# Decoder layer on one core: the input weights loaded in two halves, products of zeros ahead of the first projection, and ScalarE's first queue put in another order

## The chip, the cores and the metric

The kernel runs on one core of one Trainium2 chip. The metric is the device time of one execution in microseconds (us). An execution of the kernel before was also profiled; all positions in a trace are us from the start of its span.

## What is computed

One decoder layer in float32 on x of 4 x 1024 tokens with 256 features and a context of 4 x 154 tokens: a gated linear recurrence, an alignment by dynamic time warping, a linear map in the frequency domain, with a residual and a layer norm behind each. The change concerns only the start of the recurrence:

```python
xz = jnp.einsum('btd,ed->bte', x, Win)
xi, z = jnp.split(xz, 2, axis=-1)
log_lam = -C * softplus(omega) * sigmoid(jnp.einsum('bti,ji->btj', xi, Wl) + bl)
v = jnp.einsum('bti,ji->btj', xi, Wv) + bv
...                                  # a recurrence of 1024 steps in t gives h
return jnp.einsum('bti,di->btd', jax.nn.silu(z) * h, Wout)
```

Of the 1024 rows of `Win` the first 512 give xi and the last 512 give z. The kernel does not compute l = xi Wl and v = xi Wv in two steps: it first multiplies the weights themselves (the composite, `Wl Win_x` and `Wv Win_x`, 256 x 512 each), and then takes l and v from x directly.

## The kernel before, in words

The program is a row of blocks: `recurrence_block`, a block that runs only for unusual data (skipped here), `project_and_distance_block`, `alignment_block`, `output_block`. The engines (TensorE, VectorE, ScalarE, GpSimd and SyncE, which issues the loads) have a queue each, written out by hand; the order in a queue is the order in the code, and semaphores tie them together.

`recurrence_block` works through time in 8 groups of 128 steps. For each group TensorE makes four kinds of projections, z, l, v and x (this last is xi), of 4 channel blocks `c` each. `project` makes one block: two products of 128 x 128 weights by 128 x 512 moving columns (one for each half `k` of the 256 features), summed in PSUM bank `PJ[c]`. A float32 product of 512 columns stands as two records in the trace. ScalarE then empties the bank (`evac_z` with Silu into HG, `evac_l` with Sigmoid into lam, `evac_v` into V, Copy into X), and VectorE scans and multiplies what it gets. A bank is used by all kinds in turn, so the next kind waits until the bank is emptied.

The prologue, before the loop over groups, does the following.

- SyncE issues the loads in the order: all of `win_t` (transposed `Win`, 1024 KB, semaphore `ld["in"]`), two of x for group 0, `win_x` and `wlv` (the operands of the composite, 512 and 2048 KB, kept in HG for the time being, semaphore `ld["w"]`), four small tables (`ld["small"]`), x for group 1, and the output weights.
- TensorE makes z of group 0 (16 records at L182), then the composite (4 banks, 32 records at L281), then l of group 0 and three blocks of v.
- ScalarE has an exponential and a logarithm for the decay rate (`sp`, L365 and L367, behind the small tables), then four copies of the composite from PSUM into `wc` (L400, semaphore `s_wce`), then the four `evac_z` of group 0 (L373), then the four `evac_l` (L378).
- VectorE sets tiles to constants (L501), computes `slope`, and waits for lam.

The order is held by these waits. l's first product waits for all four copies, and for its bank to be emptied of z:

```python
te.wait_ge(s_wce, 4)
te.wait_ge(s_const, 9)
for c in range(CT):
    project("l", 0, 0, c)
```

Of the kernel before, what the change touches and what calls it, by code (L numbers as in the profile page):

```python
# [6 lines left out]
ACT = mybir.ActivationFunctionType  # L7
AX = mybir.AxisListType
F32 = mybir.dt.float32
BF16 = mybir.dt.bfloat16  # L10
I32 = mybir.dt.int32

P = 128
B, T, D = 4, 1024, 256
DI = 512
KD = D // P
CT = DI // P
L = 32
# [14 lines left out]
NI = T // P  # L33
NT = B * NI
EARLY_TILES = 10
P0_AT, Q_AT, GRAM_AT, LEVEL_AT = 0, (4, 8, 13), 20, 23

# [5 lines left out]
def load_tokens(sp, dram, X1, i):  # L44

    return sp.dma_start(X1[:, i * B:(i + 1) * B, :], dram["x_tok"].rearrange("(b i p) d -> p i b d", b=B, p=P)[:, i])

def recurrence_block(nc, dram, HG, X1, ahead, cst):
# [8 lines left out]
    with ExitStack() as ctx:  # L58
        def sb(name, shape, dt=F32):
            return ctx.enter_context(nc.sbuf_tensor(name, shape, dt))  # L60

        def sem(name):
            return ctx.enter_context(nc.semaphore(name))
# [3 lines left out]
        GR, TI, CQ, CP = bank[4:8]  # L67
# [6 lines left out]
        win_t = homes[2].rearrange("p (k n) -> p k n", k=KD)  # L74
        bias = cst["bias"]
        tri = cst["tri"]
        lam = [sb(f"lam{i}", [P, SEG, L1]) for i in range(2)]
        S = sb("S", [P, SEG, L1])
# [5 lines left out]
        keep = sb("keep", [P, CB, L1])  # L84
        E = sb("E", [P, CB, L1])
# [4 lines left out]
        w = [sb(f"w{i}", [P, NCH]) for i in range(2)]  # L90
# [4 lines left out]
        Sd = sb("Sd", [P, NCH, B, L])  # L95
        qs = sb("qs", [P, 1])
        tab = sb("tab", [P, 3])
        idle = sb("idle", [P, L], BF16)
        rng = sb("rng", [P, 2])
        sp = sb("sp", [P, 8, CT])  # L100
        st = sb("a_st", [P, 2, 6])
        mv = sb("a_mv", [P, EARLY_TILES, 2])
        sd = sb("a_sd", [P, EARLY_TILES])
        rs = sb("a_rs", [P, EARLY_TILES])
        nm = sb("a_nm", [P, EARLY_TILES])
        slope = cst["slope"]
        HGf = HG[:, :, :, :].rearrange("p c b t -> p (c b t)")
        wlv = HGf[:, 0:2 * CT * DI].rearrange("p (w i j) -> p w i j", w=2, i=CT)
        win_x = HGf[:, 2 * CT * DI:2 * CT * DI + CT * D].rearrange("p (i d) -> p i d", i=CT)

        ld = {k: sem("ld_" + k) for k in ("in", "w", "small", "x")}
        s_const, s_wc, s_wce, s_slope = sem("s_const"), sem("s_wc"), sem("s_wce"), sem("s_slope")
        pe = {k: sem("pe_" + k) for k in "lzvx"}
        ev = {k: sem("ev_" + k) for k in "lvxz"}
# [14 lines left out]
        @block.sync  # L129
        def _(sp_):  # L130
            def load_x(g, par):
                for k in range(KD):
                    sp_.dma_start(xT[:, par, k], dram["x_t"][k][:, :, bass.ds(g * GT, GT)]).then_inc(ld["x"], 16)

            sp_.dma_start(win_t[:, :, :], dram["win_t"].rearrange("(k p) n -> p k n", p=P)).then_inc(ld["in"], 16)
            load_x(0, 0)
            sp_.dma_start(win_x, dram["win"][0:DI, :].rearrange("(i p) d -> p i d", p=P)).then_inc(ld["w"], 16)
            sp_.dma_start(wlv, dram["wlv_t"].rearrange("w (i p) j -> p w i j", p=P)).then_inc(ld["w"], 16)
            sp_.dma_start(bias[:, :, :], dram["bias"]).then_inc(ld["small"], 16)
            for k in ("tri", "eye", "quad"):  # L140
                sp_.dma_start(cst[k][:], dram[k]).then_inc(ld["small"], 16)

            sp_.wait_ge(ld["x"], 16 * KD)
            load_x(1, 1)
            sp_.dma_start(ahead["wout"][:], dram["wout_t"].rearrange("(c p) d -> p c d", p=P)).then_inc(ahead["ld_w"], 16)
            with sp_.Fori(1, NG // 2) as pair:
                for par in range(2):

                    sp_.wait_ge(pe["l"], (pair * 2 + (par - 1)) * CT + 1)
                    load_x(pair * 2 + par, par)  # L150

            sp_.dma_start(ahead["ctxT"][:], dram["ctx_t"].rearrange("k p b s -> p k b s")).then_inc(ahead["ld_c"], 16)
            sp_.wait_ge(pe["x"], CT * (NG - 1))
            load_tokens(sp_, dram, X1, 2).then_inc(ahead["ld_x"][2], 16)
            sp_.wait_ge(pe["v"], CT * NG)
            for i in range(2):
                load_tokens(sp_, dram, X1, i).then_inc(ahead["ld_x"][i], 16)
# [13 lines left out]
        def _(te):  # L171
# [4 lines left out]
            def multiply(kind, par, c, k):  # L176
                if kind in "lv":
                    lhs = wc[:, 0 if kind == "l" else 1, k, c * P:(c + 1) * P]
                else:
                    o = DI * (kind == "z") + c * P  # L180
                    lhs = win_t[:, k, o:o + P]
                return te.matmul(PJ[c][:, :], lhs, xT[:, at(par), k].rearrange("p o b t -> p (o b) t"), start=(k == 0), stop=(k == KD - 1))  # L182

            def project(kind, G, par, c, k0=0, k1=KD):
                if k0 == 0:
                    start = isinstance(G, int) and G == 0
                    before = {"l": ("x", 1), "z": ("l", 0), "v": ("z", 0), "x": ("v", 0)}
                    if start:
                        before.update(l=("z", 0), v=("l", 0))
                    if not (start and kind == "z"):  # L190
                        te.wait_ge(ev[before[kind][0]], CT * (G - before[kind][1]) + c + 1)
                    if not isinstance(par, int) and (kind, c) in (("v", CT - 1), ("l", 0)):
                        carry()
                    if kind == ("z" if start else "l") and c == 0:
                        te.wait_ge(ld["x"], (G + 1) * (16 * KD))
                for k in range(k0, k1):
                    last = multiply(kind, par, c, k)
                if k1 == KD:
                    last.then_inc(pe[kind], 1)
# [12 lines left out]
            def carry():  # L212

                te.matmul(TI[0:L, 2 * P:2 * P + 1], idle[:, 0:L], idle[:, 0:1], start=True, stop=True)  # L214
# [36 lines left out]
            def early(n, part):  # L251

                out = PJ[n % CT][:, 0:D]
                if part == 0:
                    if n == 0:
                        te.wait_ge(ahead["ld_w"], 16)
                        te.wait_ge(s_g, NCH * (EARLY_TILES // B + 1))
                    if n < CT:
# [11 lines left out]
                for m in range(a, b):  # L270
                    early(m // 2, m % 2)

            te.wait_ge(ld["in"], 16)
            for c in range(CT):
                project("z", 0, 0, c)

            te.wait_ge(ld["w"], 32)
            for j in range(2):
                for m in range(KD):
                    for i in range(CT):  # L280
                        last = te.matmul(bank[4 + 2 * j + m][:, :], win_x[:, i, m * P:(m + 1) * P], wlv[:, j, i, :],  # L281
                                         start=(i == 0), stop=(i == CT - 1))
                    last.then_inc(s_wc, 1)
            te.wait_ge(s_wce, 4)
            te.wait_ge(s_const, 9)
            for c in range(CT):
                project("l", 0, 0, c)
            for c in range(CT - 1):
                project("v", 0, 0, c)

            def body(g, par, chain, do_vx, do_zl):
                nxt = 1 - par
# [68 lines left out]
        @block.scalar  # L361
        def _(act):

            act.wait_ge(s_slope, 2)
            act.activation(sp[:, 1], sp[:, 0], ACT.Exp, scale=-1.0).then_inc(s_slope, 1)  # L365
            act.wait_ge(s_slope, 4)
            act.activation(sp[:, 3], sp[:, 2], ACT.Ln).then_inc(s_slope, 1)  # L367
            def bank_view(c):
                return PJ[c][:, :].rearrange("p (b n l) -> p b n l", b=B, n=NCH)

            def evac_z(G, c):
                act.wait_ge(pe["z"], CT * G + c + 1)
                act.activation(HG[:, c, :, bass.ds(G * GT, GT)], PJ[c][:, :].rearrange("p (b t) -> p b t", b=B),  # L373
                               ACT.Silu).then_inc(ev["z"], 1)
# [19 lines left out]
            def evac_y(G, lv):  # L394
                act.wait_ge(pe_y, len(LEVELS) * G + lv + 1)
                act.activation(Ym[:, :, :].rearrange("p n l -> p (n l)"), TI[:, 0:P], ACT.Copy).then_inc(act_y, 1)  # L396

            for i in range(4):
                act.wait_ge(s_wc, i + 1)
                act.activation(wc[:, i // 2, i % 2, :], bank[4 + i][:, :], ACT.Copy).then_inc(s_wce, 1)  # L400
            for c in range(CT):
                evac_z(0, c)
            act.wait_ge(ld["small"], 64)
            act.wait_ge(s_const, 9)
            for c in range(CT):
# [30 lines left out]
            def body(g, par, chain, do_vx, do_zl):  # L436
# [48 lines left out]
                if not do_vx:  # L485
                    for n in range(4, EARLY_TILES, 2):
                        deviation(n)
# [8 lines left out]

        @block.vector
        def _(dve):
            consts = [(lam[0], 0.0), (lam[1], 0.0), (S, 0.0), (keep, 1.0), (E, 0.0), (Sd, 0.0), (idle, 0.0)]
            for i, (t, val) in enumerate(consts):  # L500
                dve.memset(t[:], val).then_inc(s_const, 1)  # L501
            dve.wait_ge(s_const, len(consts))
# [1531 lines left out]
```

## Time and profile before

| | |
|---|---|
| time, median of 3 runs | 705.05 us (704.95 to 706.53) |
| profiled execution, its own time | 704.56 us |
| its span in the trace | 702.8 us |
| TensorE busy | 585.9 us, 83% |
| VectorE busy | 570.9 us, 81% |
| ScalarE busy | 347.7 us, 49% |
| mean granted TensorE clock | 0.892 |

In the rows of a timeline the columns are: start in us, duration in us, engine, line, operation, output<-input, tile shape, count, and in brackets the idle time of the engine before it with what ended it. SPq is the queue of SyncE, PEld the weight loads of TensorE.

### The profile page before, as it was taken

The numbers are of one execution on the slowest core, as the hardware profiler recorded it, in microseconds if no ns is written. First come the engines' busy times: TensorE is split into PE (matmuls) and PEld (weight loads), VectorE is DVE, ScalarE is ACT, GpSimd is POOL, SyncE is SP. The second block draws the span as 40 slices with busy tenths as digits, with TensorE's granted clock in tenths as the row PEclk, the third lists the DMA queues.
The fourth block names the chain that finished last, engine by engine and source line by source line (L and its number), as shares of the span: only waits on it lengthen the run. The fifth ranks groups of instructions, "written<-read, shape, count | busy, mean of one in ns | idle before, by whom it ended". The sixth has DMA issues, their size and how long they took to land. (4 is left out here: it accounts for less than half of the span.)

```text
span 702.8 us, 24055 instructions
## 1 busy us (share of the span) xinstructions
PE 585.9 (83%) x10055; PEld 358.8 (51%) x10060; DVE 570.9 (81%) x1828; ACT 347.7 (49%) x786; POOL 13.8 (2%) x26
## 2 busy tenths in 40 slices
PE   5899998999999999999898489897777544757996
PEld 2344444444444444435376377776665332545884
DVE  4037798898989989898988779877889988886995
ACT  1376563746546464664611154554123241756897
POOL 0000000000000000000000230000001000000000
PEclk9999999999999999999989799999558555556999
DMA  9001010010101002000100250002000000000113
GB/s 305 5 1 31 2 31 3 1 30 0 30 0 30 0 0 66 0 30 0 61 3 1 78 125 2 3 2 74 9 6 1 1 3 3 3 4 2 61 61 121
DMA packets 22455, 20.91 MB, mean 30 GB/s; under 512 B 1066, under 2 KB 20837, under 8 KB 22373
## 3 DMA queue, kind: packets, MB, share of 16 engines
q1 hardware_dynamic: 22373, 19.77, 9.2%
q8 instruction: 57, 0.93, 0.5%
q14 instruction: 25, 0.20, 0.1%
HBM read 15.58 MB, written 4.19 MB: 28 GB/s over the span
## 5 line engine op out<-in xcount | busy, mean ns | idle before, releaser
L182 PE MATMUL bank<-x_all 128*128 (+1 forms) x512 | 253.0, 617 | 13.3 <-DMA x_all<-in_x_t 7.9
L182 PEld LDWEIGHTS bank<-x_all 128*128 128x128 f32 x512 | 87.7, 191 | 86.9 <-issue 73.9
L1171 PE MATMUL b_bank<-wout,HG 128*128 128x256 f32 x176 | 45.6, 404 | 8.9 <-PEq L789 8.4
L550 DVE TENSOR_TENSOR_SCAN S<-keep,lam 128x528 f32<-128x528 f32 x32 | 39.9, 1255 | 2.0 <-DVE St L623 1.2
L664 DVE TENSOR_TENSOR_SCAN H<-lam,E 128x528 f32<-128x528 f32 x32 | 40.2, 1257 | 1.1
L1171 PEld LDWEIGHTS b_bank<-wout,HG 128*128 128x128 f32 x176 | 33.1, 198 | 15.1 <-issue 8.5
L1545 PE MATMUL c_bank<-unit,Zd 32*32 32x32 bf16 x616 | 20.8, 193 | 23.3 <-DVE Zd L1776 20.8
L1498 PE MATMUL c_bank<-tri,Zd 32*32 32x32 f32 x1472 | 29.5, 250 | 10.7 <-issue 9.0
L373 ACT ACTIVATE HG<-bank 128x512 f32 (+1 forms) x32 | 18.7, 594 | 38.7 <-PE bank L182 38.7
L1736 DVE TENSOR_TENSOR_SCAN HG<-HG 128x65 f32<-128x65 f32 x92 | 32.6, 354 | 4.5 <-ACT HG L1652 1.1
L1776 DVE TENSOR_TENSOR_SCAN Zd<-F,Zd 128x65 bf16<-128x65 bf16 x93 | 32.8, 353 | 4.1 <-ACT F L1641 0.8
L214 PEld LDWEIGHTS bank<-idle 128*32 128x32 bf16 x76 | 7.0, 92 | 54.8 <-ACT Ym L396 23.3
L1498 PEld LDWEIGHTS c_bank<-tri,Zd 32*32 32x32 f32 x1472 | 28.1, 175 | 12.9 <-issue 12.9
L1855 PE MATMUL d_bank<-Mf,x2T 128*128 128x256 f32 x128 | 32.8, 378 | 0.0
L391 ACT ACTIVATE V<-bank,bias 128x512 f32<-128x512 f32 x32 | 20.8, 677 | 17.3 <-PE bank L182 17.3
L1545 PEld LDWEIGHTS c_bank<-unit,Zd 32*32 32x32 bf16 x616 | 13.4, 98 | 31.3 <-DVE Zd L1776 24.0
L1204 PE MATMUL b_bank<-ctxT,x1T 128*32 128x77 f32 x1024 | 23.1, 232 | 6.8 <-DVE Zd L1342 6.8
L410 ACT ACT_TABLE_LOAD x22 | 28.2, 1283 | 0.4
L1240 ACT ACTIVATE sd<-mv,eps 128x1 f32<-128x1 f32 x22 | 6.5, 294 | 43.2 <-DVE mv L1311 43.2
L384 ACT ACTIVATE lam<-bank,bias 128x384 f32<-128x384 f32 (+1 forms) x36 | 15.9, 477 | 22.8 <-PE bank L182 15.4
L396 ACT ACTIVATE Ym<-bank 128x128 f32<-128x128 f32 x32 | 8.9, 278 | 36.7 <-PE bank L223 36.5
L240 PEld LDWEIGHTS bank<-H,x_all 128*32 128x32 f32 x1024 | 11.8, 111 | 26.3 <-DVE H L664 23.7
(248 smaller groups left out, 1266.6 us busy)
## 6 DMA issues: line engine op xcount, KB each, us to landing
x_all<-in_x_t SPq DMA_DIRECT2D x16, 256.0 KB, 3.1
x_all<-in_x_tok SPq DMA_DIRECT2D x8, 512.0 KB, 4.8
out_y<-x_all SPq DMA_DIRECT2D x8, 512.0 KB, 2.9
HG<-in_wlv_t SPq DMA_DIRECT2D x1, 2048.0 KB, 11.3
x_all<-in_win_t SPq DMA_DIRECT2D x1, 1024.0 KB, 5.2
ctxT<-in_ctx_t SPq DMA_DIRECT2D x1, 616.0 KB, 5.5
HG<-in_win SPq DMA_DIRECT2D x1, 512.0 KB, 6.6
wout<-in_wout_t SPq DMA_DIRECT2D x1, 512.0 KB, 7.3
```

Of the source, the lines that this page charges most:

```text
L182: return te.matmul(PJ[c][:, :], lhs, xT[:, at(par), k].rearrange("p o b t -> p (o b) t"), start=(k == 0), stop=(k == KD - 1))
L391: act.activation(seg(V[par], c), bank_view(c), ACT.Identity, bias=bias[:, 1, c:c + 1]).then_inc(ev["v"], 1)
L410: act.activation(tab[:, i:i + 1], cst["eps"][:, 0:1], function)
L550: dve.tensor_tensor_scan(flat(S, n), keep[:, :, :].rearrange("p s l -> p (s l)"), flat(lam[par], n), 0.0, ALU.mult, ALU.add).then_inc(s_sc ...
L664: dve.tensor_tensor_scan(h1[:, :, :].rearrange("p s l -> p (s l)"), flat(lam[par], n), E[:, :, :].rearrange("p s l -> p (s l)"), 0.0, ALU. ...
L1171: last = te.matmul(PO[n % 2][:, 0:D], token_tile(HG[:, c], i), wout[:, c, :], start=(c == 0), stop=(c == CT - 1))
L1204: last = te.matmul(PD[jb % 2][L * b:L * b + L, HR * h:HR * h + HR], own, half_rows(ctxT[:, k, b, :], h), start=(k == 0), stop=(k == KD - 1))
L1498: last = te.matmul(turned[i % 2][q, at:at + CW], src, cst["tri"][q, 0, :], start=True, stop=True)
L1545: te.matmul(out, E[q, k, m], plus, start=True, stop=False)
L1736: dve.tensor_tensor_scan(R[:, k + 1, 1:RW], M[:, k % RING, :], Dk[:, k, :], R[:, k + 1, 0:1], ALU.min, ALU.add).then_inc(s_row, 1)
L1776: dve.tensor_tensor_scan(S[:, k, 1:TW], F[:, k, 0:LC + 1], E[:, k, 0:LC + 1], S[:, k, 0:1], ALU.add, ALU.mult).then_inc(s_path, 1)
L1855: last = te.matmul(PF[j % 4][:, 0:D], x2T[:, j % 4, k, :], Mf[:, k, :], start=False, stop=(k == KD - 1))
```

## The change

1. `win_t` is loaded in two halves with a semaphore each: the z half first, the x half (`ld["in_x"]`) behind the small tables. `wlv` becomes two loads too, its second half with the semaphore `ld["wv"]`. The composite's operands move to other places in HG, because `evac_z` now writes HG before they are read.
2. TensorE starts with 18 products of zeros, 128 x 32 stationary (`idle`) by 512 moving columns (`E`, read as bfloat16), which wait only for the first two of VectorE's constants. VectorE sets those two tiles first.
3. TensorE's l waits for two copies of the composite instead of four, and v for four.
4. ScalarE loads the table of Silu first, then does the four `evac_z` of group 0, then the exponential, the logarithm and the four copies.

```diff
+WARM = 18
...
+            def load_in(kind):
+                own = slice(DI, 2 * DI) if kind == "z" else slice(0, DI)
+                src = dram["win_t"].rearrange("(k p) n -> p k n", p=P)[:, :, own]
+                sp_.dma_start(win_t[:, :, own], src).then_inc(ld["in_" + kind], 16)
+
+            load_in("z")
             load_x(0, 0)
...
-            te.wait_ge(ld["in"], 16)
+            te.wait_ge(s_const, 2)
+            for i in range(WARM):
+                te.matmul(TI[0:L, :], idle[:, 0:L], E[:, :, :].rearrange("p s l -> p (s l)").bitcast(BF16)[:, 0:512],
+                          start=True, stop=True)
+            te.wait_ge(ld["in_z"], 16)
             for c in range(CT):
                 project("z", 0, 0, c)
 
             te.wait_ge(ld["w"], 32)
             for j in range(2):
+                if j == 1:
+                    te.wait_ge(ld["wv"], 16)
...
-            te.wait_ge(s_wce, 4)
+            te.wait_ge(s_wce, 2)
             te.wait_ge(s_const, 9)
             for c in range(CT):
                 project("l", 0, 0, c)
+            te.wait_ge(s_wce, 4)
             for c in range(CT - 1):
                 project("v", 0, 0, c)
+            te.wait_ge(ld["in_x"], 16)
...
-            act.wait_ge(s_slope, 2)
-            act.activation(sp[:, 1], sp[:, 0], ACT.Exp, scale=-1.0).then_inc(s_slope, 1)
-            act.wait_ge(s_slope, 4)
-            act.activation(sp[:, 3], sp[:, 2], ACT.Ln).then_inc(s_slope, 1)
...
+            act.wait_ge(s_const, 1)
+            act.activation(tab[:, 1:2], idle[:, 0:1], ACT.Silu)
+            for c in range(CT):
+                evac_z(0, c)
+            act.wait_ge(s_slope, 2)
+            act.activation(sp[:, 1], sp[:, 0], ACT.Exp, scale=-1.0).then_inc(s_slope, 1)
+            act.wait_ge(s_slope, 4)
+            act.activation(sp[:, 3], sp[:, 2], ACT.Ln).then_inc(s_slope, 1)
             for i in range(4):
                 act.wait_ge(s_wc, i + 1)
                 act.activation(wc[:, i // 2, i % 2, :], bank[4 + i][:, :], ACT.Copy).then_inc(s_wce, 1)
-            for c in range(CT):
-                evac_z(0, c)
...
-            consts = [(lam[0], 0.0), (lam[1], 0.0), (S, 0.0), (keep, 1.0), (E, 0.0), (Sd, 0.0), (idle, 0.0)]
+            consts = [(idle, 0.0), (E, 0.0), (lam[0], 0.0), (lam[1], 0.0), (S, 0.0), (keep, 1.0), (Sd, 0.0)]
```

TensorE's queue from the start of the program, before. `bank<-x_all` is a product for a projection (x and `win_t` lie in `x_all`), `bank<-HG` one of the composite; what a row waits for stands in brackets:

```order
L182 MATMUL bank<-x_all 128x512 [waits ld_x,ld_in]
L182 MATMUL bank<-x_all 128x512 x7
L281 MATMUL bank<-HG 128x512 [waits ld_w]
L281 MATMUL bank<-HG 128x512 x15
L182 MATMUL bank<-x_all 128x512 [waits ev_z,s_const,s_wce]
```

The same stretch of TensorE's queue now:

```order
L282 MATMUL bank<-E,idle 32x512 [waits s_const]
L282 MATMUL bank<-E,idle 32x512 x17
L189 MATMUL bank<-x_all 128x512 [waits ld_x,ld_in_z]
L189 MATMUL bank<-x_all 128x512 x7
L294 MATMUL bank<-HG 128x512 [waits ld_w]
L294 MATMUL bank<-HG 128x512 x7
L294 MATMUL bank<-HG 128x512 [waits ld_wv]
L294 MATMUL bank<-HG 128x512 x7
L189 MATMUL bank<-x_all 128x512 [waits ev_z,s_const,s_wce]
```

18 products stand ahead of z, the composite has a wait in its middle, and the rest has kept its order.

ScalarE's queue from the start of the program, before. A table load goes ahead of the first activation whose function the active table lacks; the rows at L400 are the copies, those at L373 `evac_z`, those at L378 `evac_l`:

```order
L365 ACT_TABLE_LOAD
L365 ACTIVATE sp<-sp 128x4 [waits s_slope]
L367 ACT_TABLE_LOAD
L367 ACTIVATE sp<-sp 128x4 [waits s_slope]
L400 ACTIVATE x_all<-bank 128x512 [waits s_wc] x4
L373 ACT_TABLE_LOAD
L373 ACTIVATE HG<-bank 128x4x128 [waits pe_z] x4
L378 ACT_TABLE_LOAD [waits pe_l,s_const]
L378 ACTIVATE lam<-bank,bias 128x4x4x32 [waits ld_small]
```

The same stretch of ScalarE's queue now, with `evac_z` at L384, the copies at L419 and `evac_l` at L389:

```order
L410 ACT_TABLE_LOAD
L410 ACTIVATE tab<-idle 128x1 [waits s_const]
L384 ACTIVATE HG<-bank 128x4x128 [waits pe_z] x4
L414 ACT_TABLE_LOAD
L414 ACTIVATE sp<-sp 128x4 [waits s_slope]
L416 ACT_TABLE_LOAD
L416 ACTIVATE sp<-sp 128x4 [waits s_slope]
L419 ACTIVATE x_all<-bank 128x512 [waits s_wc] x4
L389 ACT_TABLE_LOAD [waits pe_l,s_const]
L389 ACTIVATE lam<-bank,bias 128x4x4x32 [waits ld_small]
```

`evac_z` and its table load have gone from behind the copies to the front; the two small activations and their table loads have gone from the front to between `evac_z` and the copies.

## Rows read from the trace of the kernel before

**Rows 1.** The timeline of TensorE's products, first 50 us.

```profile
7.91 8.93 PE L182 MATMUL bank<-x_all 128*128 128x512 f32 x16 [7.91 <-DMA x_all<-in_x_t]
16.67 13.90 PE L281 MATMUL bank<-HG 128*128 128x512 f32 x32
33.25 15.69 PE L182 MATMUL bank<-x_all 128*128 128x512 f32 x36 [2.69 <-ACT HG L373]
```

**Rows 2.** The timeline of ScalarE, 30 to 37 us.

```profile
30.60 0.60 ACT L400 ACTIVATE x_all<-bank 128x512 f32<-128x512 f32 x1 [2.84 <-PE bank L281]
31.22 1.28 ACT L373 ACT_TABLE_LOAD   x1
32.51 2.07 ACT L373 ACTIVATE HG<-bank 128x512 f32<-128x512 f32 x4
35.32 1.28 ACT L378 ACT_TABLE_LOAD   x1 [0.74 <-PE bank L182]
```

**Rows 3.** The waits of all engines, first 60 us: total, times, longest.

```profile
DVE lam L546 <- ACT lam L378: 21.4, 1, 21.4
```

**Rows 4.** The timeline of weight loads, one ahead of each record of z.

```profile
9.75 0.34 PEld L182 LDWEIGHTS bank<-x_all 128*128 128x128 f32 x1 [0.52 <-issue]
10.60 0.34 PEld L182 LDWEIGHTS bank<-x_all 128*128 128x128 f32 x1 [0.52 <-issue]
...
12.38 0.19 PEld L182 LDWEIGHTS bank<-x_all 128*128 128x128 f32 x1 [0.24 <-issue]
12.81 0.19 PEld L182 LDWEIGHTS bank<-x_all 128*128 128x128 f32 x1 [0.24 <-issue]
```

**Rows 5.** Loads: issues with KB of each and us from issue to landing.

```profile
HG<-in_wlv_t SPq DMA_DIRECT2D x1, 2048.0 KB, 11.3
x_all<-in_win_t SPq DMA_DIRECT2D x1, 1024.0 KB, 5.2
quad<-in_quad SPq DMA_DIRECT2D x1, 2.0 KB, 7.8
```

**Rows 6.** The timeline of SyncE's queue.

```profile
3.39 0.51 SPq L138 DMA_DIRECT2D HG<-in_wlv_t  x1
...
7.91 0.43 SPq L141 DMA_DIRECT2D quad<-in_quad  x1
```

**Rows 7.** A window: us, products busy (count), granted clock, DMA share, GB/s.

```profile
3.00:4.00 1.00, 0.00 (x0) 1.00 1.01 406
```

**Rows 8.** The timeline of VectorE, first 17 us.

```profile
1.26 1.82 DVE L501 MEMSET lam<- 128x2112 f32 x1 [1.26 <-PEq L2024]
3.46 1.82 DVE L501 MEMSET lam<- 128x2112 f32 x1 [0.39 <-issue]
...
8.11 0.50 DVE L501 MEMSET E<- 128x528 f32 x1
...
9.10 0.07 DVE L501 MEMSET idle<- 128x16 uint32 x1
```

**Rows 9.** The timeline of TensorE, two bfloat16 runs in the alignment.

```profile
518.29 0.63 PE L1511 MATMUL c_bank<-up,eyeb 128*128 128x512 bf16 x1 [0.34 <-issue]
518.72 0.63 PE L1510 MATMUL c_bank<-stay,eye 128*128 128x512 bf16 x1
...
541.01 0.38 PE L1511 MATMUL c_bank<-up,eyeb 128*128 128x512 bf16 x1
541.23 0.38 PE L1510 MATMUL c_bank<-stay,eye 128*128 128x512 bf16 x1
```

**Rows 10.** The timeline of TensorE, start of the output block.

```profile
640.00 0.80 PE L1836 MATMUL d_bank<-Cs,PTa 128*128 128x256 bf16 x3 [2.57 <-PEq L1360]
```

**Rows 11.** Windows of TensorE: length, products busy (count), clock, DMA, GB/s.

```profile
557.00:558.00 1.00, 0.38 (x1) 0.50 0.00 0
...
561.00:562.00 1.00, 0.79 (x32) 0.94 0.00 0
```

**Rows 12.** Windows in the output block, all engines' busy times, then the clock.

```profile
643.00:644.00 1.00, 0.88 (x7) 0.41 (x5) 0.93 (x4) 0.30 (x1) 0.00 (x0) 0.98 0.00 0
```

More of the change, by code:

```diff
@@ L106, in recurrence_block @@
         slope = cst["slope"]
[L107 to L111, printed above, removed]
+        wlv = HG[:, 0:2, :, T - DI:T]
+        win_x = HG[:, 2, :, T - D:T]
+        ld = {k: sem("ld_" + k) for k in ("in_z", "in_x", "w", "wv", "small", "x")}
         s_const, s_wc, s_wce, s_slope = sem("s_const"), sem("s_wc"), sem("s_wce"), sem("s_slope")
@@ L133, in load_x @@
                     sp_.dma_start(xT[:, par, k], dram["x_t"][k][:, :, bass.ds(g * GT, GT)]).then_inc(ld["x"], 16)
-            sp_.dma_start(win_t[:, :, :], dram["win_t"].rearrange("(k p) n -> p k n", p=P)).then_inc(ld["in"], 16)
+            def load_in(kind):
[3 more added lines that the diff above has]
+            load_in("z")
             load_x(0, 0)
             sp_.dma_start(win_x, dram["win"][0:DI, :].rearrange("(i p) d -> p i d", p=P)).then_inc(ld["w"], 16)
-            sp_.dma_start(wlv, dram["wlv_t"].rearrange("w (i p) j -> p w i j", p=P)).then_inc(ld["w"], 16)
+            sp_.dma_start(wlv[:, 0], dram["wlv_t"][0].rearrange("(i p) j -> p i j", p=P)).then_inc(ld["w"], 16)
+            sp_.dma_start(wlv[:, 1], dram["wlv_t"][1].rearrange("(i p) j -> p i j", p=P)).then_inc(ld["wv"], 16)
             sp_.dma_start(bias[:, :, :], dram["bias"]).then_inc(ld["small"], 16)
@@ L141, in _ @@
                 sp_.dma_start(cst[k][:], dram[k]).then_inc(ld["small"], 16)
+            load_in("x")
             sp_.wait_ge(ld["x"], 16 * KD)
```

## The prediction, made before the changed kernel ran

> **What bounds the kernel now.** I read the timeline of TensorE's products first, because everything in the prologue hangs on it. Three rows matter: z starts at 7.91, the composite at 16.67, l at 33.25 [rows 1]. TensorE is idle before z (7.91 us, for the loads) and before l (2.69 us, for ScalarE's first Silu); between z and the composite nothing is lost. Then I read ScalarE's timeline to see what l waited for. The last copy of the composite runs at 30.60, then a table load of 1.28 us, then the four `evac_z` from 32.51 [rows 2]. l needs the bank that the first of them empties. So the copy, the table load and the first Silu lie end to end between the composite and l. Last, the waits: VectorE stands still for 21.4 us until the last `evac_l` is there [rows 3], and its first scan comes behind that. The recurrence is a chain from this point: groups follow each other, and the later blocks follow the last group. The loads of later groups wait for counters of TensorE, so they move along. What makes l start earlier moves everything behind it by as much. The question is only when l starts.
>
> **Z: when it can start, and how long it takes.** TensorE's weight loads go one ahead of each record. Early in z they are 0.85 us apart (9.75 to 10.60), later 0.43 (12.38 to 12.81) [rows 4]: half and full speed, 1.2 and 2.4 GHz. (The window's clock column does not show this first half-speed stretch [rows 7]; I read it from the distances.) From 12.38 to the composite at 16.67 go ten records, so 0.429 each. 16 records at full speed take 6.86 us, and z took 16.67 - 7.91 = 8.76: half speed cost 1.90 us. That is 4.4 records, so the rate rose about 3.6 us after z began.
>
> z needs its half of `win_t` and x. Before, 1024 KB and 512 KB had to land [rows 5], done by 7.91. Now 512 KB less lie ahead; at 406 GB/s [rows 7] that is 1.3 us, so z's data are there at about 6.6.
>
> **The 18 products of zeros.** They wait for two constants. VectorE starts at 1.26; `idle` takes 0.07 and `E` 0.50, and there may be a gap of 0.39 between two of them [rows 8]: ready between 1.83 and 2.22. I take 2.2 for the first product, with the handover. A bfloat16 product of 512 columns goes every 0.43 us at half speed (518.29 to 518.72) and every 0.22 at full speed (541.01 to 541.23) [rows 9]. When does the clock rise? Three places show TensorE going from slack to dense work: z, 3.6 us as above; the output block, whose products start at 640.00 and which is at 0.98 in the window from 643 [rows 10, 12], 3.0 us; and the alignment, where dense products start in the window from 557, busy for its last 0.38 us, and which is at 0.94 in the window from 561 [rows 11], some 3.5 us. I take 3.4. Then 8 products run at half speed (3.4 us) and 10 at full (2.15): the last is done at 2.2 + 5.55 = 7.75. The products thus hold z back by about 1.1 us beyond its data (7.75 against 6.6), and pay with the 1.90 us of half speed: z starts 0.16 us earlier than before, and ends at 7.75 + 6.86 = 14.61 instead of 16.67.
>
> **From z to l.** The composite's 32 records take 32 x 0.429 = 13.73 us. Its operands: `wlv` landed at 3.39 + 11.3 = 14.7 [rows 5, 6], with 4096 KB up to there. Its first half now has 1536 KB less ahead of its end (3.9 us at 406 GB/s): 10.8, and the second 13.4, needed at 14.61 + 6.86 = 21.5. Neither is waited for. If that cover were gone, each us late would be one us lost.
>
> l then waits for two copies, for its bank, and for constants. `evac_z` is done about 0.7 us behind z, 15.3. ScalarE then has a table load, the exponential, a table load and the logarithm, 1.28 + 0.2 + 1.28 + 0.2, with VectorE's small steps between: ready at about 18.5, if the small tables have landed; they did at 7.91 + 7.8 = 15.7 [rows 5, 6] and have 512 KB less ahead now. The first copy's bank is ready at 14.61 + 3.43 = 18.0, the second at 21.5, copied by 22.2. l wants the second at 28.3, so 6 us cover this new order. What is queued behind the exponential on ScalarE is just these four copies. v wants the fourth copy, done 0.6 us behind the composite, 6.9 us before v begins. The x half of `win_t`, now behind the small tables, was wanted only when the 33rd record of [rows 1]'s third row ran, near 47; a load of 512 KB issued near 9 has tens of us. These edits cost nothing.
>
> So the 2.85 us between the composite's end at full speed (16.67 + 13.73 = 30.40) and l's start (33.25) go: copy, table load and Silu no longer stand there. l starts at 14.61 + 13.73 = 28.34.
>
> The sum: 0.16 (z starts earlier) + 1.90 (z at full speed) + 2.85 (no wait before l) = 4.9 us. Behind l the same pieces follow: `evac_l` still has its table load of 1.28 us behind the first block of l, for that load waits for l as before [rows 2]. The profiled execution took 704.56 us (span 702.8); the change makes that 699.65. It lies 0.5 below the median of the runs, so I put the changed median at 705.05 - 4.9 = 700.15.
>
> **A rule against it.** In the trace above the rate rose within 3.0 to 3.7 us, so 7 to 9 of the 18 products run at half speed. The Trainium skill (TensorE: Matmul & The Clock Gate, Part 1: The HAM clock gate) says that the number of products that run at the low clock is not a property of the kernel: the same kernel showed 6, 11 or 14 of them. By that rule 14 here would put the last product at 2.2 + 14 x 0.427 + 4 x 0.215 = 9.0. No row here shows so late a rise. The case that it would make is the second rival, whose price comes from rows.
>
> **The rivals.**
> - *The products of zeros don't raise the clock.* They use 32 of 128 stationary columns and multiply nothing but zeros; none of the three rises above had such operands, and products alone don't guarantee full speed, for at 518.29 they run 0.43 apart [rows 9]. For it speaks only that. Then the 18 take 7.7 us, z starts at 9.9 at half speed like before (8.76), the composite at 18.66, l at 32.4: gain 0.85 us, time 704.2. Chance 7%.
> - *The clock rises late*, at the end of the 18 or just behind them. All 18 at half speed and z at full: z from 9.9 to 16.76, l at 30.49, gain 2.8; with 14 at half speed z starts at 9.0, gain 3.6. Time 701.4 to 702.3. Chance 12%.
> - *Half speed is held far into the composite: slower than before.* With the fill at half speed l would start at 9.9 + 48 x 0.429 + 0.43 for each record at half speed = 30.5 + 0.43 n. From n = 7 nothing is gained; from n = 12 the time is over by 0.3%; all 48 would be +17.9 us. Against it: z's own 4.4 records are the trace's only number for such work. Chance 2%.
> - *The time comes back later.* TensorE is at half speed for much of the alignment, and where its clock rises there may shift against the work when all starts 4.9 us earlier. The three runs of before spread over 1.6 us, which bounds what such shifts did so far. A gain cut to under 3 us in this way, 702 or more: 5%.
> - *The change moves nothing*, because l is held by another wait, such as the copies behind small tables that land late: they would have to land behind 30 instead of 15. 1%.
>
> **How the numbers follow.** The forecast, l at 28.3 and about 700.15, has 73%. Its own range: start of the fill 1.9 to 2.5, rise 3.0 to 3.7 us after (half of it counts), 0.8 us of spread between runs: 699.1 to 701.2. For 8 in 10 I take in part of the late rise: 699.0 to 702.0. 0.3% is 2.1 us, about what a measurement of this kernel can tell from no change. Faster by more than that: the forecast, the late rise, and most of the giving back, 0.90. Within: zeros that don't raise the clock and some of the rest, 0.08. Slower: 0.02.
>
> **What would show it.** In the timeline of the changed kernel: first product of zeros at about 2.2, distances of 0.43 and then 0.22 us from about 5.6; z at 7.75 with weight loads 0.43 apart from the start; the composite at 14.6; no idle time before l at 28.3; the last `evac_l` 4.9 us earlier, and the start of the output block at 635.1 instead of 640.00. Wrong would be: distances of 0.85 in z (the first two rivals), a wait of the composite for a load, a wait of l for ScalarE, or an output block that starts less early than l did.

## The result and the profile after

The changed kernel takes 699.71 us (median of 6 runs, 697.96 to 701.84) beside 705.79 us for the kernel before in the same comparison (6 runs, 704.72 to 707.65). The ratio is 0.9903, 95% interval 0.988 to 0.9926: 6.8 us less, and at least 5.2 us. (The two medians themselves lie 6.1 us apart; where this text turns a ratio into us, it multiplies.) On a second chip the ratio was 0.9894 (0.9852 to 0.9937). The forecast was 4.9 us, with 3.05 to 6.05 us as the range of the gain (699.0 to 702.0 against 705.05). Its direction and its mechanism in the prologue hold, but there is more gain than it names. That 699.71 us lies inside 699.0 to 702.0 is luck: the kernel before took 0.7 us more in this comparison than the 705.05 us that the range was laid against. In the profiled executions the span went from 702.8 to 696.8 us, the time from 704.56 to 698.65.

TensorE's timeline of the changed kernel, first 45 us (compare [rows 1]):

```profile
1.52 6.94 PE L282 MATMUL bank<-E,idle 128*32 128x512 bf16 x18 [1.52 <-DVE E L518]
8.38 7.13 PE L189 MATMUL bank<-x_all 128*128 128x512 f32 x16
15.35 13.90 PE L294 MATMUL bank<-HG 128*128 128x512 f32 x32
29.09 15.61 PE L189 MATMUL bank<-x_all 128*128 128x512 f32 x36
```

There is no idle time from 1.52 on in these rows. z starts 0.47 us later than before but takes 6.97 us instead of 8.76; l starts 13.74 us behind the composite's start instead of 16.58. Together: -0.47 + 1.79 + 2.84 = 4.16 us.

Its timeline of ScalarE (compare [rows 2]) shows that nothing in the new order is waited for:

```profile
15.55 0.60 ACT L384 ACTIVATE HG<-bank 128x512 f32<-128x512 f32 x1 [1.12 <-PE bank L189]
16.17 1.28 ACT L414 ACT_TABLE_LOAD   x1
...
19.09 0.58 ACT L419 ACTIVATE x_all<-bank 128x512 f32<-128x512 f32 x1
22.42 0.60 ACT L419 ACTIVATE x_all<-bank 128x512 f32<-128x512 f32 x1 [2.75 <-PE bank L294]
...
29.29 0.60 ACT L419 ACTIVATE x_all<-bank 128x512 f32<-128x512 f32 x1 [2.83 <-PE bank L294]
31.07 1.28 ACT L389 ACT_TABLE_LOAD   x1 [1.19 <-PE bank L189]
```

The second copy, which l waits for, runs at 22.42, 6.1 us before it could matter. VectorE's wait for lam, 21.4 us before [rows 3], is in the list of waits:

```profile
DVE lam L563 <- ACT lam L389: 15.9, 1, 15.9
```

It ends at 37.00 instead of 41.24, 4.24 us earlier.

**Where the rest came from.** I laid VectorE's instructions of the two traces side by side, each by its own start. The changed kernel leads by 4.24 us up to 111 us (before's time), by 5.79 from 115 us on, and by 6.01 at the end; the output block starts at 633.99 instead of 640.00. So 1.55 us come in one step, 70 us behind the last edited line. TensorE's timeline of the kernel before at that place:

```profile
106.75 1.99 PE L208 MATMUL bank<-KB,x_all 128*32 128x64 f32 x128 [0.52 <-DVE KB L590]
108.56 0.27 PE L240 MATMUL bank<-H,x_all 128*32 128x1 f32 x13
110.23 0.35 PE L240 MATMUL bank<-H,x_all 128*32 128x1 f32 x19 [1.41 <-issue]
```

and of the changed kernel:

```profile
102.50 1.99 PE L215 MATMUL bank<-KB,x_all 128*32 128x64 f32 x128 [0.52 <-DVE KB L607]
104.31 0.45 PE L247 MATMUL bank<-H,x_all 128*32 128x1 f32 x32
```

Before, TensorE stood still for 1.41 us in the midst of 32 like products, waiting for nothing that the profile shows; now it doesn't. The same kind of stall is regular where products are very short, as in the alignment of the changed kernel:

```profile
484.82 2.57 PE L1515 MATMUL c_bank<-tri,Zd 32*32 32x32 f32 x128 [1.07 <-issue]
488.55 2.57 PE L1515 MATMUL c_bank<-tri,Zd 32*32 32x32 f32 x128 [1.16 <-issue]
492.28 2.57 PE L1515 MATMUL c_bank<-tri,Zd 32*32 32x32 f32 x128 [1.16 <-issue]
```

128 records with a weight load each are 256 instructions, 2.57 us of work, then about 1.1 us of nothing, every 3.73 us. This looks like instructions that are fetched in blocks of 256 and used up faster than they arrive. The Trainium skill (Runtime: NRT & Kernel Launch, Instruction fetch mechanics) says that an engine refills in blocks of 256 instructions, and that crossing into the next one is mostly hidden. The block size agrees with the 128 pairs; "mostly hidden" does not hold in this stretch.

The traces show such fetches. Beside the queue of the loads each has a queue of kind `instruction` with 57 packets of 16 KB. The view of the DMA queues, kernel before, 104 to 114 us (packets, MB, share):

```profile
q8 instruction: 2, 0.03, 1.3%
```

Its rival B: the 1.55 us have another cause, in ScalarE's or the composite's order. Later a theory C came up: the 2.69 us of idle time before l, gone in the changed kernel, are sometimes followed by a stretch at the lower clock as well.

### The profile page after: what moved, and what is told of

Same layout as the page of the kernel before. It is cut to its first block and busy times, and to the rows that moved or that the text cites. A ratio compares the mean times of both kernels' runs of the same rounds, so it can differ in the third digit from the quotient of the medians.

```text
span 696.8 us, 24101 instructions
## 1 busy us (share of the span) xinstructions
PE 591.7 (85%) x10078; PEld 360.1 (52%) x10078; DVE 570.6 (82%) x1828; ACT 348.2 (50%) x787; POOL 13.0 (2%) x26
## 5 line engine op out<-in xcount | busy, mean ns | idle before, releaser
L384 ACT ACTIVATE HG<-bank 128x512 f32 (+1 forms) x32 | 19.0, 594 | 48.6 <-PE bank L189 48.6
L407 ACT ACTIVATE Ym<-bank 128x128 f32<-128x128 f32 x32 | 8.9, 278 | 36.8 <-PE bank L230 36.6
L247 PEld LDWEIGHTS bank<-H,x_all 128*32 128x32 f32 x1024 | 11.8, 111 | 26.1 <-DVE H L681 23.7
```

## Experiments

Each ran beside the kernel before; ratios are against it. Single executions of one kernel differ by 3 to 11 us, so I read times from the ratios and mechanisms from the traces.

**1. The products of zeros alone**, in the kernel before, with VectorE's new order of constants. `E_as_bf16` stands in these diffs for `E` read as bfloat16 in one row.

```diff
+            te.wait_ge(s_const, 2)
+            for i in range(18):
+                te.matmul(TI[0:L, :], idle[:, 0:L], E_as_bf16[:, 0:512], start=True, stop=True)
             te.wait_ge(ld["in"], 16)
```

> The kernel before with the 18 products of zeros and the new order of VectorE's constants, nothing else. Both theories: first product at 1.5, z at about 8.4 at full speed (or 7.9 if the clock rises earlier), composite at 15.2 instead of 16.67, l at 31.8: 1.4 us from the clock. Theory A (where the borders of TensorE's instruction pages fall decides the rest): the 1.41 us stall at the products of L240 near 110 us is gone too, gain 2.9 us, about 702.5. Rival B (the later 1.5 us have nothing to do with code position, but with the composite's or ScalarE's order): the stall stays, gain 1.4 us, about 704.2.

Ratio 0.9948 (0.9917 to 0.998), 704.37 beside 706.69 us. Its timeline of TensorE:

```profile
1.52 5.57 PE L275 MATMUL bank<-E,idle 128*32 128x512 bf16 x18 [1.52 <-DVE E L505]
7.94 7.11 PE L182 MATMUL bank<-x_all 128*128 128x512 f32 x16 [0.86 <-DMA x_all<-in_x_t]
14.88 13.92 PE L285 MATMUL bank<-HG 128*128 128x512 f32 x32
31.49 17.39 PE L182 MATMUL bank<-x_all 128*128 128x512 f32 x36 [2.69 <-ACT HG L377]
```

The composite starts 1.8 us earlier, and there is no stall in the second group. That decides between A and B; the ratio, 3.7 us with an interval from 1.4 to 5.9, holds both. But the 36 records from l on take 17.39 instead of 15.69 us. The windows of TensorE (length, products busy with their count, granted clock, DMA share, GB/s) show why:

```profile
31.00:32.00 1.00, 0.51 (x1) 0.96 0.00 0
32.00:33.00 1.00, 1.00 (x3) 0.50 0.00 0
...
34.00:35.00 1.00, 1.00 (x2) 0.50 0.00 0
35.00:36.00 1.00, 1.00 (x3) 0.84 0.00 0
```

Behind the idle time of 2.69 us the clock falls to 1.2 GHz for 3.4 us, and 1.7 us are lost. I had not expected this; it is theory C.

**2. The instructions without the work.** The edit is against experiment 1:

```diff
-                te.matmul(TI[0:L, :], idle[:, 0:L], E_as_bf16[:, 0:512], start=True, stop=True)
+                te.matmul(TI[0:L, 0:1], idle[:, 0:L], E_as_bf16[:, 0:1], start=True, stop=True)
```

In the kernel before:

> The kernel before with 18 products of one column at the start in place of the 18 of 512: same number of instructions, hardly any work. Theory A: z still starts at 7.9 and partly at half speed, l at 33.25 as before, but the 1.41 us stall near 110 us is gone: gain 1.5 us, about 704.2. Rival B: nothing changes, about 705.7. If the clock rises early from such short products too, z is shorter by up to 1.9 us.

Ratio 0.997 (0.9938 to 1.0001). The prologue is that of before (z at 8.15, l at 33.58), and the stall near 110 us is gone. The interval just touches 1, and agrees with a gain of 1.5 us, 0.9979.

**3. No products of zeros, in the changed kernel.**

```diff
-WARM = 18
+WARM = 0
```

> The changed kernel with WARM = 0. z starts when its data are there, 6.6, partly at half speed (8.8 us instead of 6.9), composite at 15.4, l at 29.1: as early as with the 18 products. Theory A: the code is 36 instructions shorter, the stall of 1.4 us comes back, gain over before 4.2 us, about 701.5. Rival B: no stall, gain 5.8 us, about 699.9, the same as the changed kernel.

Ratio 0.9947 (0.9911 to 0.9982). The timeline of TensorE has the stall again, one record earlier than before:

```profile
103.97 1.99 PE L215 MATMUL bank<-KB,x_all 128*32 128x64 f32 x128 [0.53 <-DVE KB L607]
105.78 0.27 PE L247 MATMUL bank<-H,x_all 128*32 128x1 f32 x12
107.29 0.36 PE L247 MATMUL bank<-H,x_all 128*32 128x1 f32 x20 [1.24 <-issue]
```

I was wrong on the start of z: its data were there at 7.17, not 6.6, and the clock rose later than in z before, 5.4 us behind z's start, so l started at 30.54 and not 29.1.

**4. Short products in the changed kernel**, the edit of experiment 2 there, on two chips.

> The changed kernel with 18 products of one column in place of the 18 of 512. Prologue as without any (z 6.6, composite 15.4, l 29.1). Theory A: no stall, since the instruction count is that of the changed kernel: gain 5.8 us, 699.9, 1.4 less than no_fill. Rival B: same time as no_fill.

> short_products_after once more, on the chip of changed_again: z at 7.2, partly at half speed, composite at 16.0 to 16.8, l at 29.7 to 30.6, so 0.6 to 1.5 us behind changed_again, and the time 0.6 to 1.5 us more: that is what the zeros are worth. Rival (the products of zeros are worth nothing): equal times.

Ratios 0.9914 (0.9881 to 0.9948) and 0.9923 (0.9898 to 0.9949). The timeline of the first around that place:

```profile
104.02 1.99 PE L215 MATMUL bank<-KB,x_all 128*32 128x64 f32 x128 [0.53 <-DVE KB L607]
105.83 0.45 PE L247 MATMUL bank<-H,x_all 128*32 128x1 f32 x32
```

Prologue as in experiment 3 (l at 30.57), no stall: as theory A has it. From the products of L215 near 104 us to the next group's takes 41.63 us, and 43.01 in experiment 3.

**5. The changed kernel once more, and with 12 products of zeros.** The edit of the second:

```diff
-            for i in range(WARM):
+            for i in range(12):
...
+            for i in range(6):
+                te.matmul(TI[0:L, 0:1], idle[:, 0:L], E_as_bf16[:, 0:1], start=True, stop=True)
```

> The changed kernel itself, for comparison on one chip. The 18 products start at 1.5; where the clock rises in them differs between executions (3.1 us behind their start in fill_alone, 6.1 us in the changed kernel's trace). z starts between 7.2 (early rise; its data land then) and 8.4 to 9.2 (late). l at 27.9 to 29.9, no stall near 106 us. About 6 us under the kernel before. The last products of the composite and the first of l follow without idle time, so the dip of the clock that fill_alone showed at 32 to 35 is not there.

> The changed kernel with 12 products of zeros and 6 of one column (same instruction count). They end at 6.7 at the latest, z starts with its data at 7.2. If the products held z back (my reading of the changed kernel's trace): composite at 14.1 to 14.6, l at 27.9 to 28.3, 0 to 1.2 us earlier than with 18, time 0.6 us less in the middle. Rival (12 are too few to raise the clock before z): z partly at half speed, composite at 15 to 16, time up to 1.5 us more than with 18.

Ratios 0.9894 (0.9852 to 0.9937) and 0.9895 (0.9854 to 0.9936). TensorE with 12:

```profile
1.52 4.62 PE L282 MATMUL bank<-E,idle 128*32 128x512 bf16 x12 [1.52 <-DVE E L521]
5.97 0.29 PE L285 MATMUL bank<-E,idle 128*32 128x1 bf16 x6
7.11 7.10 PE L189 MATMUL bank<-x_all 128*128 128x512 f32 x16 [0.84 <-DMA x_all<-in_x_t]
```

In this execution z starts at 7.11 with its data and at full speed, and l at 27.78, against 28.32 in changed_again and 29.09 in the first trace. In the time no difference can be told. Short products on this chip had 0.9923: the zeros are worth about 2 us by these ratios, with intervals that overlap. In the traces of this chip l starts at 30.98 with short products, 2.66 us behind changed_again, where 0.6 to 1.5 was expected: the clock rose 6.2 us behind z's start there. (In the first trace of the changed kernel it rose 5.9 us behind the first product, not 6.1 as the expectation says.)

**6. ScalarE's order alone.** The kernel before with edit 4 and 3 of the change and the operands' new places in HG; the loads of `wlv` are two, but all awaited ahead of the composite. VectorE's new order of constants is in it too.

```diff
-            te.wait_ge(s_wce, 4)
+            te.wait_ge(s_wce, 2)
...
+            act.wait_ge(s_const, 1)
+            act.activation(tab[:, 1:2], idle[:, 0:1], ACT.Silu)
+            for c in range(CT):
+                evac_z(0, c)
+            act.wait_ge(s_slope, 2)
+            act.activation(sp[:, 1], sp[:, 0], ACT.Exp, scale=-1.0).then_inc(s_slope, 1)
```

> The kernel before with ScalarE's new order, l's wait for two copies, the new places of the composite's operands and VectorE's new order of constants, but the whole win_t first and no products of zeros. z at 7.9 partly at half speed, composite at 16.7 as before, no idle time before l: l at 30.4, 2.85 us earlier. Instruction count as before, so the stall of 1.4 us near 106 us stays. Time 2.9 us under before. Rival (the order on ScalarE only moves the wait, to the copies behind the small tables): l later than 31, gain under 2 us.

Ratio 0.9953 (0.9926 to 0.998), 3.3 us. The timeline of TensorE:

```profile
17.23 13.90 PE L281 MATMUL bank<-HG 128*128 128x512 f32 x32
30.97 15.61 PE L182 MATMUL bank<-x_all 128*128 128x512 f32 x36
```

13.74 us from the composite to l, 2.84 less than before, as forecast. l itself starts at 30.97 and not at 30.4, because the clock rose 4.9 us behind z's start, 1.2 later than in the kernel before. The stall near 106 us is there, 1.68 us behind the 12th record (theory A again). The rival falls: no wait has taken the place of the one removed.

**7. The wait before l filled with zeros**, once alone and once with experiment 1.

```diff
+            te.wait_ge(s_wce, 1)
+            te.wait_ge(s_const, 7)
+            for i in range(12):
+                te.matmul(GR[0:L, :], idle[:, 0:L], E_as_bf16[:, 0:512], start=True, stop=True)
             te.wait_ge(s_wce, 4)
```

> The kernel before with 12 products of zeros between the composite and l, in the 2.7 us in which TensorE waits for ScalarE; nothing else. l still starts at 33.2. Theory C (that idle time lets the clock fall in part of the executions, as in the trace of fill_alone, at 1.7 us each time): no dip of the clock before 340 us in the trace, the median 0.3 to 1.2 us under the kernel before, by the share of the executions that have the dip. Rival (the dip belongs to fill_alone's own early products): the same time as before.

> fill_alone with the 12 products of zeros in the wait before l as well. z at 7.9 to 8.4, composite 14.8 to 15.3, l at 31.5 to 31.9. Theory C: no dip at 32 us, so the first evac_l chain ends 1.4 to 1.8 us earlier than before (lam at 39.4 to 39.9 instead of 41.2), and no stall near 106 us: gain 3.0 us, ratio 0.9955 or less. Rival: as fill_alone in all.

Ratios 0.9992 (0.997 to 1.0014) and 0.9934 (0.991 to 0.9957). Neither trace has the dip; with both fills lam is ready at 39.93, 1.3 us earlier than before. But alone the filling gains nothing that can be told, though it shifts the code too, and its trace has no stall near 110 us. I had expected 0.3 to 1.2 us from the dip and had overlooked the shift. The stall alone, 1.4 us, is 0.998 and fits the interval; with half of the dip's 1.7 us besides it would be 0.9967, just outside. So this run gives the dip no support, and does not settle how often the kernel before has it.

**8. The order of the loads undone**, in the changed kernel.

```diff
             load_in("z")
+            load_in("x")
             load_x(0, 0)
```

> The changed kernel with both halves of win_t ahead of x. z's data land at 7.9 instead of 7.2. The 18 products end between 7.0 and 8.5, so z starts at 7.9 to 8.5: 0 to 0.9 us later than in the changed kernel, the time 0.4 us more in the middle, ratio about 0.990. The order of the loads is worth little as long as the products of zeros stand ahead of z. Rival (the loads are worth their 1.3 us in full): ratio 0.992.

Ratio 0.9918 (0.9885 to 0.995). That is nearer to the rival's 0.992 than to my 0.990, and the interval holds both. z starts at 8.04 with its data, later than the 7.62 of changed_again and earlier than the 8.38 of the changed kernel's first trace; TensorE waits 0.30 us for the data behind the last product of zeros. Where the clock rises early the wait is longer, 0.86 us in fill_alone. With the data at 7.2, the split is thus worth between nothing and some 0.7 us by these traces, depending on when the clock rises.

**9. The border moved by four records.** The edit is against experiment 2:

```diff
-            for i in range(18):
+            for i in range(4):
                 te.matmul(TI[0:L, 0:1], idle[:, 0:L], E_as_bf16[:, 0:1], start=True, stop=True)
```

> The kernel before with 4 products of one column at its start (short_products_before had 18). Theory A (the position of the code decides): in the kernel before TensorE stalls behind the 13th record of the second group's first dot products (L240); 4 products more put the border 4 records earlier, behind the 9th, still in the dense stretch, so the stall of about 1.4 us stays and the time is that of the kernel before. Rival (products early in the program remove the stall, wherever the border falls): no stall near 110 us, 1.5 us less.

Ratio 1.0018 (0.9974 to 1.0063). Its timeline of TensorE:

```profile
108.91 1.99 PE L208 MATMUL bank<-KB,x_all 128*32 128x64 f32 x128 [0.53 <-DVE KB L594]
110.72 0.23 PE L240 MATMUL bank<-H,x_all 128*32 128x1 f32 x9
```

The tenth record follows at 112.32: the stall stands behind the 9th, exactly four earlier than in the kernel before. This trace also has the dip of the clock behind the wait before l (33.4 to 36.8 us).

## Why the prediction fell short

**The sum up to l: right in kind, 0.7 us off.** Forecast 4.9, measured 4.16 in the profiled execution (4.9 in changed_again, where the clock rose earlier, so how near the sum comes is partly luck). Term by term:

| term | forecast | first trace | why |
|---|---|---|---|
| z starts | 0.16 earlier | 0.47 later | clock rises 5.9 us behind the first product, not 3.4 |
| z at full speed | 1.90 | 1.79 | right |
| no wait before l | 2.85 | 2.84 | right (2.84 in experiment 6 too) |

The start of the 18 products was 1.52, not 2.2, since VectorE begins at 0.82 now. The weight loads ahead of them, in the changed kernel's timeline:

```profile
6.19 0.15 PEld L282 LDWEIGHTS bank<-E,idle 128*32 128x32 bf16 x1 [0.28 <-issue]
6.61 0.15 PEld L282 LDWEIGHTS bank<-E,idle 128*32 128x32 bf16 x1 [0.28 <-issue]
7.04 0.15 PEld L282 LDWEIGHTS bank<-E,idle 128*32 128x32 bf16 x1 [0.28 <-issue]
7.43 0.53 PEld L282 LDWEIGHTS bank<-E,idle 128*32 128x32 bf16 x3 [0.23 <-issue]
...
8.92 0.19 PEld L189 LDWEIGHTS bank<-x_all 128*128 128x128 f32 x1 [0.24 <-issue]
9.35 0.19 PEld L189 LDWEIGHTS bank<-x_all 128*128 128x128 f32 x1 [0.24 <-issue]
```

They are 0.43 us apart up to the one at 7.04, the fifteenth, which goes ahead of its product: 14 products at 1.2 GHz, then faster. z's are 0.43 apart from the start, which for float32 is 2.4 GHz. I had taken 3.0 to 3.7 us for the rise from three rows. (One of the three was worked out a little low: 4.4 records at 0.85 us are 3.8 us in z, not 3.6; the trace has 3.7.) The 14 traces of this study give, from the first dense product to the rise, 3.1 to 6.2 us: in the kernel before 3.7, in the changed kernel 5.9 and again 4.3. Three rows that happened to agree were no bound. The Trainium skill (TensorE: Matmul & The Clock Gate, Part 1: The HAM clock gate) says that the number of slow products varies, with 14 among its cases; I had it as a rival at 12%, and the trace agrees with it, with 14. z's data came at 7.2 instead of 6.6 (experiment 3), and the loads ran slower than the 406 GB/s that I took from [rows 7]; no run tells why. The window of the changed kernel, all engines' busy times, then clock, DMA share and GB/s:

```profile
3.00:4.00 1.00, 1.00 (x3) 0.30 (x2) 0.67 (x1) 0.00 (x0) 0.00 (x0) 1.00 0.97 225
```

**The step that failed** is the sentence "What makes l start earlier moves everything behind it by as much". It missed what the change does to code that it doesn't touch. The 18 products move the borders of the instruction blocks, and a stall of 1.4 us in the second group disappears. Shown: four traces have the stall, behind the 13th (before), 12th (no_fill, scalar_order_alone) and 9th record (four_short_products) of L240 or L247, and all ten traces with a shift of 12 records or more have none. Experiments 3 and 4 differ in nothing else and lie 1.4 us apart in the second group.

How far the border moved can be read in each trace from the first run of short products in the alignment, which ends at a border. Before, with four short products, and in the changed kernel:

```profile
486.01 3.87 PE L1498 MATMUL c_bank<-tri,Zd 32*32 32x32 f32 x196 [1.72 <-PEq L1087]
490.20 3.75 PE L1502 MATMUL c_bank<-tri,Zd 32*32 32x32 f32 x192 [1.73 <-PEq L1091]
480.27 3.48 PE L1515 MATMUL c_bank<-tri,Zd 32*32 32x32 f32 x177 [1.73 <-PEq L1104]
```

It is 196 records before, 192 with 4 products more, 195 in no_fill and scalar_order_alone, 178 in experiments 1 and 2, 177 in the changed kernel and its three variants of the same length, 183 with 12 products in the wait before l and 165 with both fills. So in the changed kernel the border moved 19 records, from 13 records behind the end of L208 to 6 ahead of it: behind the 122nd of L215's 128, still in the dense stretch. What changed is how soon the fetch starts. By this count the instruction packet starts 0.7 to 1.1 us ahead of the border in the four traces with the stall, and TensorE goes on 2.2 to 2.7 us behind its start; in the ten others it starts 3.0 us or more ahead. The 256 instructions ahead of the border then reach back to L208's wait of 0.5 us or to the longer projection products ahead of it, and no longer lie wholly in the dense stretch. This last sentence is an inference from the count.

**What stays partly open.** The dip of the clock behind the wait before l is in 2 of the 4 traces of kernels that have this wait unfilled, and in none of the 10 others; where it is, it costs 1.7 us (fill_alone) and 1.4 us (four_short_products). The changed kernel has no such wait, so part of its gain in the median may be this, at most half of 1.7 us if half is the share. Experiment 7 did not confirm it in the times. With it the parts make 4.2 (or 4.9, as in changed_again) + 1.5 + 0.9 = 6.6 to 7.3 us, beside 6.8 measured; without it 5.7 to 6.4, inside the interval of 5.2 to 8.5 as well, and beside 6.1 us between the medians and 5.9 us between the two profiled executions. The dip is not needed to close the sum.

**The rivals.** Zeros do raise the clock: after 14 of them here, and z ran at full speed in all five traces that had 18. The late rise came true with 14 slow products; the gain up to l was then 4.16 us, where that rival had 3.6, because the products began 0.7 us earlier than I took. Half speed held into the composite: in no trace. Time that comes back later: not here. The clock's later dips may be part of why single executions spread; this is not shown. In short_products_again one lies at 358 to 361 us in dense products, and changed_again has none there; from 363 us to the end these two drift 2.3 us further apart. A hidden wait of l for the copies: no.

## What to carry to other kernels

When a profile shows an engine waiting for nothing ("issue") amid a run of very short instructions, count the instructions between such places, and look for packets of the queue of kind `instruction` beside them. If the distance is constant, any edit ahead of it moves the stall, and an experiment that adds instructions needs a partner with the same number of idle ones. Products of zeros ahead of the first loads are worth about what half speed would cost the first real products; more of them than the data's arrival needs is waste, and how many run slow is decided anew in each execution. A short wait on TensorE can cost more than its own length, since the clock may fall behind it (1.7 and 1.4 us in two traces of four here).

## Unexpected in the hardware

- TensorE stalls every 256 instructions in the alignment, for 0.9 to 1.4 us in the traces of before and changed (periods of 3.5 to 4.0 us), and 0.7 to 1.7 us in the first eight blocks of all 14. One dense stretch of 160 records in a loop's first pass is enough for one stall, in four of 14 traces.
- Instruction fetches stand in the trace as packets of 16 KB in a queue of their own. In the four traces with the stall TensorE went on 1.2 to 1.5 us behind the packet's landing.
- From the first dense product to 2.4 GHz it took between 3.1 and 6.2 us in 14 traces: 3.1 to 5.9 with products of zeros, 3.1 to 6.2 with z's own.
- 2.69 us of idle time were followed, in two of four traces, by 3.4 us at 1.2 GHz.
